# Normalised tiles written by ScalarE as x * rstd + shift, with the shift made by VectorE

## The edit

VectorE computes `shift = -mean * rstd` for the three norms right after the reciprocal, with a drain between. ScalarE then writes x1 and the result as `x * rstd + shift`, in a new step `normals` between the copy of the turned x1 and the elu; VectorE's two operations for them (`normal` on `x1_at(i3)` and on `res`) are gone. Two waits are new on VectorE: before it overwrites `y2` and `z0`, ScalarE must have read them.

```diff
+        shift = sb("shift", [P, 3])
...
+        shift_ready = sem("shift_ready")
...
+            def normals(r):
+                i3, j4 = r - 3, r - LATER - 4
+                if first(i3) or first(j4):
+                    act.wait_ge(shift_ready, r)
+                if first(i3):
+                    act.activation(x1_at(i3), z0[:, :], ACT.Identity, bias=shift[:, 0:1],
+                                   scale=rstd[:, 0:1]).then_inc(x1_ready, 1)
+                if first(j4):
+                    need(act, final_out[j4 % 4], 16 * (min(j4, LAST) // 4))
+                    need(act, last_out[j4 % 4], 16 * ((j4 - LAST) // 4))
+                    act.activation(res[j4 % 4][:, :], y2[:, :], ACT.Identity, bias=shift[:, 2:3],
+                                   scale=rstd[:, 2:3]).then_inc(final_ready, 1)
...
                 if first(r - 4):
                     turn_x1(r - 4)
+                normals(r)
                 if first(j - 3):
                     elu(j - 3)
...
+            normals(ROUNDS - 1)
...
                 if r:
                     dve.wait_ge(std_ready, r)
                     v.reciprocal(rstd[:, :], std[:, :])
+                    settle()
+                    v.scalar_tensor_tensor(shift[:, :], mv[:, :].rearrange("p (j k) -> p j k", k=2)[:, :, 0], -1.0,
+                                           rstd[:, :], ALU.mult, ALU.mult).then_inc(shift_ready, 1)
...
                 settle()
-                if first(i3):
-                    normal(x1_at(i3), z0[:, :], 0).then_inc(x1_ready, 1)
                 if first(j3):
                     v.scalar_tensor_tensor(z2[:, :], z2[:, :], rstd[:, 1:2], bet[:, :],
                                            ALU.mult, ALU.add).then_inc(z2_ready, 1)
-                if first(j4):
-                    need(dve, final_out[j4 % 4], 16 * (min(j4, LAST) // 4))
-                    need(dve, last_out[j4 % 4], 16 * ((j4 - LAST) // 4))
-                    normal(res[j4 % 4][:, :], y2[:, :], 2).then_inc(final_ready, 1)
...
                     dve.wait_ge(elu_ready, j3 + 1)
+                    need(dve, final_ready, j3)
                     v.scalar_tensor_tensor(y2[:, :], z2[:, :], 0.0, neg[:, :], ALU.max, ALU.add)
...
                     dve.wait_ge(lin_ready, i2 + 1)
+                    need(dve, x1_ready, i2)
                     v.scalar_tensor_tensor(z0[:, :], lin_p[:, 0:C], 0.0, xs[i2 % 4][:, :],
                                            ALU.max, ALU.add).then_inc(z_ready, 1)
```

## The computation

```python
# layer 0: maximum over the first 25 neighbours, then a linear layer
agg = x[idx].max(axis=2)                      # missing neighbours: -inf, then floored at 0
out = relu(concat([x, agg]) @ W + b)
x   = layernorm(x + out)                      # "x1"
# layer 1: attention over the neighbours, 8 heads of 32
e     = leaky(s1[i] + s2[j] + edge_emb[adj])
alpha = softmax(where(adj == 0, -1e9, e))
h     = alpha @ (x @ W1)
h     = (h - mean) * rsqrt(var + 1e-5) * gamma + beta
x     = layernorm(x + elu(h))                 # the result

def _layernorm(x, axis=-1, eps=1e-5):
    m = jnp.mean(x, axis=axis, keepdims=True)
    v = jnp.var(x, axis=axis, keepdims=True)
    return (x - m) / jnp.sqrt(v + eps)
```

## The kernel as it stood

| | |
|---|---|
| time, median of 3 runs | 3126.86 us (3124.62 to 3128.2) |
| the profiled execution's own time | 3117.42 us |
| its span | 3115.7 us |
| TensorE (PE) busy | 2048.3 us, 66% |
| VectorE (DVE) busy | 2527.8 us, 81% |
| ScalarE (ACT) busy | 1064.9 us, 34% |
| GpSimd (POOL) busy | 2239.1 us, 72% |
| granted TensorE clock, mean | 0.809 of full speed |

### One profiled run, no edit

How to read it: one execution, slowest core, us unless ns; L and a number is a source line. 1 busy time by engine, 2 the same in 40 slices (tenths; PEclk the granted TensorE clock), 3 DMA queues, 4 the chain that set the end, 5 groups by cost and what they waited for, 6 DMA issues and landing times.

```text
span 3115.7 us, 30787 instructions
## 1 busy us (share of the span) xinstructions
PE 2048.3 (66%) x7119; PEld 1461.6 (47%) x7123; DVE 2527.8 (81%) x5849; ACT 1064.9 (34%) x2619; POOL 2239.1 (72%) x2327
## 2 busy tenths in 40 slices
PE   7446657656567677766776676676776656477565
PEld 2224435444445455544554454454554445366454
DVE  4798798788878988889888988789896766577676
ACT  3322323233333334343342333343342223234334
POOL 3177477777777777777777777777777777777774
PEclk9777778777778788888888888888897877689787
DMA  6677667566566666666665666666655544445443
GB/s 240 219 257 233 194 220 215 171 197 192 180 190 197 201 184 214 203 210 186 194 215 181 217 202 206 194 206 192 192 162 142 155 142 133 122 135 168 129 131 93
DMA packets 281964, 577.75 MB, mean 185 GB/s; under 512 B 66737, under 2 KB 192690, under 8 KB 265394
## 3 DMA queue, kind: packets, MB, share of 16 engines
q0 software_dynamic: 109056, 303.14, 34.5%
q1 hardware_dynamic: 172722, 272.59, 26.1%
HBM read 488.76 MB, written 86.77 MB: 185 GB/s over the span
## 4 chain that ended last, share of the span: by engine, by line
POOL 44%; issue 18%; DVE 14%; PE 6%; DVEq 3%; DMA 2%; ACT 2%; POOLq 0%; ACTq 0%; SPq 0%
POOL ring L688 43%; DVEq L1096 3%; PE att_p L987 2%; DVE agg L1315 2%; DVE pay L1142 2%; PE lin_p L950 1%; DVE ring L1454 1%; DMA ring<-table_d,top 1%; DVE pick L1192 1%; DVE adj_h L1129 1%; PE score_p L923 1%; PE wh_p L966 1%; POOL pair_s L696 1%; DMA ring<-table_d,idx 0%; DVE agg L1306 0%
## 5 line engine op out<-in xcount | busy, mean ns | idle before, releaser
L688 POOL DMA_INDIRECT ring<-nat_d,idx x1096 | 1077.9, 983 | 475.2 <-issue 354.8
L688 POOL DMA_INDIRECT ring<-table_d,idx x1096 | 1054.7, 962 | 345.9 <-issue 331.6
L987 PE MATMUL att_p<-ring,ident 128*128 128x256 f32 (+1 forms) x2384 | 573.7, 397 | 207.4 <-ACT x_t L780 127.6
L987 PEld LDWEIGHTS att_p<-ring,ident 128*128 128x128 f32 (+1 forms) x2384 | 461.5, 198 | 321.1 <-issue 182.7
L1315 DVE TENSOR_REDUCE agg<-ring 128x256 f32<-128x2560 f32 (+9 forms) x120 | 473.0, 3942 | 2.4
L950 PE MATMUL lin_p<-w_s,h_t 128*128 128x256 f32 x1024 | 435.4, 599 | 0.0
L923 PE MATMUL score_p<-pay,pick 128*128 128x323 f32 x1024 | 339.3, 479 | 32.0 <-DVE pick L1192 20.8
L950 PEld LDWEIGHTS lin_p<-w_s,h_t 128*128 128x128 f32 x1024 | 294.3, 301 | 127.7 <-issue 68.5
L937 PE MATMUL turn_p<-ident,xs 128*128 128x128 f32 x256 | 67.7, 357 | 404.7 <-ACT h_t L773 386.7
L1454 DVE TENSOR_TENSOR ring<-ring,score_p 128x1536 f32<-128x1536 f32 (+10 forms) x128 | 320.6, 2505 | 9.7 <-issue 0.3
L808 ACT ACTIVATE neg<-z 128x256 f32<-128x256 f32 x128 | 53.3, 416 | 790.9 <-DVE z L1357 790.9
(11 more groups left out here) (188 smaller groups left out, 3022.7 us busy)
## 6 DMA issues: line engine op xcount, KB each, us to landing
adj_i<-in_adj_dram SPq DMA_DIRECT2D x128, 1024.0 KB, 5.9
sorted_d<-srt SPq DMA_DIRECT2D x128, 161.5 KB, 2.7
ring<-nat_d,idx POOLq DMA_INDIRECT x1096, 2.9
ring<-table_d,idx POOLq DMA_INDIRECT x1096, 2.9
table_d<-tab SPq DMA_DIRECT2D x128, 132.0 KB, 3.6
nat_d<-pay SPq DMA_DIRECT2D x32, 514.0 KB, 4.3
pay<-in_x_dram SPq DMA_DIRECT2D x32, 512.0 KB, 7.8
xs<-sorted_d SPq DMA_DIRECT2D x128, 128.0 KB, 3.7
```

What stands on the lines that cost most here:

```text
L688: pool.indirect_dma_start(out=to[:, k * width:(k + 1) * width], out_offset=None, in_=source, in_offset=bass.IndirectOffsetOnAxis(ap=idx_at ...
L987: last = pe.matmul(att_p[:, 0:C], ident[0:on, :], r3[0:on, s, 0:C], start=(s == 0), stop=(s == k - 1))
```

## Forecast, written ahead of the run

GpSimd's successive gathers were taken to bound the kernel: 2,133 + 658 = 2,791 us, plus waits of 106.1, 23.1, 24.2 and some 30 us. A gain put at 10 us gave 3117 us, range 3098 to 3131 us.

## Measured

The edit hardly moved the run time (-0.21%).

The changed kernel took 3119.95 us (median of 31 runs, 3109.1 to 3128.28), the kernel before 3126.21 us in the same series (31 runs, 3119.25 to 3132.63). The ratio is 0.9979, with a 95% interval of 0.9973 to 0.9985: faster by about 6.5 us. The two profiled executions differ by less: 3113.11 us with a span of 3111.4 us, against 3117.42 us with a span of 3115.7 us. The granted clock of TensorE is 0.808 and 0.809 in these two. Over all executions on record it is 0.8064 in the mean with the change (33) and 0.8085 without it (49), so the change did not gain by a higher clock.

What follows compares the result with a forecast made beforehand.

Steps and rivals of the forecast that it cites:

- GpSimd's chain of gathers bounds the kernel: On GpSimd: 2,192 gathers one after another, each about 0.97 us with 0.30 us of issue before it, 2,791 us.
- most of the work taken from VectorE is off the path: On VectorE: some 55 us freed, under 0.4 us a round, most of which would not shorten the kernel.
- The sum is 10 us: Whole kernel: the total gain expected from parts of GpSimd's waits, the last five rounds and shorter gathers, giving 3117 us.
- the 23.1 us wait: On GpSimd: one stretch of waiting of 23.1 us, part of which could come back.
- the waits for VectorE: On GpSimd: waits for VectorE's work, part of which could come back; no separate size given.
- the last five rounds: At the end: rounds that follow VectorE and ScalarE, where part of the time could come back; no separate size.
- a few from shorter gathers: On GpSimd: a few of the 10 us, from gathers whose times scatter above 0.95 us.
- The shift takes 32 us and the drain 15 us of VectorE's time, and some 55 us are freed: On VectorE: 106 us removed, about 154 shifts at 207 ns and a drain of 0.1 us a round added.
- they fit in its wait: On ScalarE: 107 us of added operations fit where it waits 790.9 us in all, 6 us a round, for z.
- x1 comes some microseconds earlier: Within a round: x1 is ready some microseconds sooner, since the row search no longer stands ahead of it.
- the rival that the prediction named: ScalarE waits for the shift and brings z, exp and turned features later; 0.1 us in 155 rounds, 3142 us; slower: 0.09.
- In the first rounds the gain is near zero.: At the start: only x1's operation goes and the shift comes, so the gain there is near zero.

## Review

### Why the prediction was right, and which of its terms were off

- **The forecast was a small gain, 3117 us with 3098 to 3131 us, and 3119.95 us was measured.** It said that GpSimd's chain of gathers bounds the kernel and that most of the work taken from VectorE is off the path. That held: VectorE lost 57.3 us of busy time and the kernel 6.5 us (ratio 0.9979). More, with six idle operations a round on VectorE, which made it 168 us busier than with two, the time was the same within a few microseconds (3140.99 against 3142.79 us). That the number came so near is in part luck: two terms larger than the result, a loss of about 16 us and a gain of about 22 us, nearly cancelled, and the forecast's sum had neither.
- **The main cause of the measured gain.** It is that x1's operation left VectorE, where it stood between the picks and the second z operation, and that GpSimd's gathers then took less time. With x1 moved alone the kernel took 3121.45 us, with only the shift added 3132.35 us: 11 us between them, and 15.4 us less in the gathers. With the result moved it took 3129.07 us, and with x1 moved as well 12 us less (by the ratios 1.0016 and 0.9979), with 11.7 us less in the gathers. A gather that comes while VectorE runs an operation with two tensor inputs in SBUF ends 0.82 us after that operation's end. That such holds cost time is shown: with picks of one tensor input the kernel before took 3102.32 us, 0.8% less, with VectorE 52.0 us busier. How x1's operation makes them fewer is shown for z. With an operation between the picks and z, z held 15 gathers in the kernel before and 25 to 28 in four variants; with z right behind the picks it held 2, and 6 with x1 moved alone. The picks' own hold keeps gathers off it: behind picks of one input z held 21. But z's holds make up only 5.4 of the 15.4 us and 5.9 of the 11.7. The picks' holds fell by 7.7 and 2.7 us, for which no reason was found, in traces of one execution each.
- **"The sum is 10 us, from the 23.1 us wait, the waits for VectorE and the last five rounds, with a few from shorter gathers."** The step failed in its places and in its order. Each of those waits grew, to 23.6 us for the first and from 12.8 to 15.5 us for VectorE's maximum, and the last rounds cost 3.4 us more (3.3 with the shift alone); the gathers' own time fell by 9.4 us and is the whole gain. The prediction named the scatter above 0.95 us, and did not look at what stood beside the long ones.
- **"The shift takes 32 us and the drain 15 us of VectorE's time, and some 55 us are freed", with no price on the path.** The shift took 165 ns and not 207, 25.5 us, and the gap for the drain 0.074 us (median) and not 0.1; 106 less 32 less 15 is 59 us and not 55, and 57.3 us were measured. But the two had a price: the shift and drain alone made the kernel slower by 0.29%, about 9 us. The measured 6.5 us are what is left of two larger terms: the added parts cost about 16 us (ratio 1.0050 with two idle operations of the old kind put back on VectorE), 9 of them the shift and drain, and the removed operations gave back about 22 us.
- **"ScalarE takes 256 operations of about 0.42 us, and they fit in its wait; x1 comes some microseconds earlier."** They took 0.60 us, 153.9 us in all. ScalarE's wait for z fell from 790.9 to 291.9 us, and the new wait for the shift is 378.0 us, so there was room for them. x1 did come earlier: it ends 1.04 us after the round's reciprocal starts, where it was 4.86 us (medians). That alone gained nothing, as the kernel with two idle operations put back has it too and took 3142.79 us. And VectorE's wait for the elu grew from 46.7 to 74.9 us. This is the rival that the prediction named, ScalarE bringing its results later, at 15.5 us. It seems to be there, smaller: by the two ratios, 1.0050 less 1.0029, ScalarE's part and the new waits cost about 6 us; that difference is hardly clear of its uncertainty of 0.18%.
- **"In the first rounds the gain is near zero."** Gather 240 was issued 2.7 us later than before. But with x1 moved alone, whose first rounds are the same program, it was 8.6 us later, so a difference of a few microseconds in the start of one execution says nothing.

### What to carry to other kernels

Where GpSimd's issue of gathers is the bound, count the gathers that take longer than the rest, and look for the VectorE operation whose end stands a fixed time ahead of theirs. One with two tensor inputs in SBUF can be worth rewriting with one, even when VectorE gets busier: here VectorE had 52.0 us more work and the kernel took 0.8% less. A change that leaves VectorE's load off the path still moves its operations against the gathers, and that can be worth more than the waits one sums up. Take a small net result apart: here +9 us for the shift, about +6 us for ScalarE's part and -22 us for the removed operations stood behind -6.5.

### What the runs showed of the hardware that was not expected

- Gathers issued by GpSimd take 0.94 to 0.95 us beside most of VectorE's work, and up to 2.36 us beside two picks of 128x512 with two tensor inputs in SBUF. A product of two tensors, one of them in PSUM, did not lengthen them: 0.945 us in the mean of 269. Four tensor_scalar operations of 128 columns in each pick's place, 298 ns each against 683 ns for the pick, brought the gathers held by picks from 82 to 15, not to none. The Trainium skill, "SBUF — State Buffer", section "Who interferes with whom", says that a VectorE instruction with two SBUF inputs contends with a GpSimd instruction that reads SBUF. The gathers here agree, and each reads its indices from SBUF.
- ScalarE's Identity on 128x256 with scale and bias both from a column per partition took 607 and 596 ns; its operations with plain numbers took 416 ns on the same shape (the elu's).
- VectorE can be 255 us busier (2726.0 against 2470.5 us) and the kernel only 21 us slower.
